# Output tiles of 16 steps x 8 samples, finished inside a sequential scan

### What does this kernel compute?

```python
def _L1_cond_ref(x, t_emb, W_in, W_conv, b_conv, ln_g, ln_b, W_xproj, W_dt, b_dt, A_log, D, W_out):
    xr, gate = jnp.split(x @ W_in.T, 2, axis=-1)
    xr = xr + t_emb[:, None, :]
    ...                                     # causal convolution of 4 taps, silu
    xn = (xc - mu) / jnp.sqrt(var + 1e-05) * ln_g + ln_b
    Bm, Cm, dt = jnp.split(xn @ W_xproj.T, 3, axis=-1)
    dt = jnp.tanh(dt @ W_dt.T + b_dt) * 0.01
    A = -jnp.tanh(A_log)
    Ad = 1.0 + dt * A
    Bd = Bm * jnp.minimum(jnp.linalg.norm(xn, axis=-1, keepdims=True), 1.0)
    def step(h, inputs):
        ad, bd, xt, ct = inputs
        h = jnp.clip(h * ad[:, :, None] + bd[:, :, None] * xt[:, None, :], -10.0, 10.0)
        yt = jnp.einsum('bd,bdh->bh', ct, h)
        return (h, yt)
    _, ys = jax.lax.scan(step, h0, (Ad..., Bd..., xn..., Cm...))
    y = ys.transpose(1, 0, 2) + D * xn
    return y * jax.nn.silu(gate) @ W_out.T
```

### What does the change do?

An output tile is now 16 steps of all 8 samples. The read-outs of these 16 steps accumulate in one PSUM bank: each of the four groups of four steps uses columns of C shifted by 8 inside its 32, with zeros elsewhere, so that the tile ends with 128 useful rows, ordered (k, g, b) for step 4g + k. It is copied with the bias, gets D * xn, is transposed, gated and multiplied with W_out in the following 16 steps, on the same engines as before; only the last tile is made after the scan, with its sum and its gate on VectorE. `y_d` is gone; xn is stored to `xn_d` by SyncE's queue while the parts of x are made, and loaded back by tile. `xst` and `bst` hold 2 x 16 steps and not 2 x 8 (the first buffer is filled in two halves), the store of B's second half moves to after step 32 of the scan, and the loops over rounds are unrolled.

```diff
-CH = 8
+RS = 16
+R = S // RS
+RG = RS // 4
+ZR = 8
+CW = 32 * (RS + 1)
...
-        y_d = nc.dram_tensor("y_d", (S, B, C), F32, kind="Internal").ap()
+        xn_d = nc.dram_tensor("xn_d", (S, B, C), F32, kind="Internal").ap()
...
-        cst = sb("cst", [P, 2, CH, 32])
-        xst = sb("xst", [P, 2, CH, C], BF16)
-        bst = sb("bst", [P, 2, CH, P], BF16)
-        yb = sb("yb", [P, 2, CH // 4, C])
+        cst = sb("cst", [P, 2, CW])
+        mask4 = sb("mask4", [P, 4, 40])
+        xst = sb("xst", [P, 2, RS, C], BF16)
+        bst = sb("bst", [P, 2, RS, P], BF16)
...
# SyncE, in store_parts
+                        sp.wait_ge(s["xn_ready"], b * HALVES + (t + 1))
+                        sp.dma_start(xn_d[t * P:(t + 1) * P, b, :], xc[:, b * HALVES + t, :])\
+                          .then_inc(s[f"xn_out{t}"], 16)
...
# SyncE, loads and stores of the scan
-            load_x(0, 0)
-            load_x(1, 1)
+            load_x(0, 0, RS // 2, "ld_xf")
             sp.wait_ge(s["bd_out0"], 16 * (len(PAIRS) + 3))
-            load_b(0, 0)
-            load_b(1, 1)
-            store_b(1)
-            sp.wait_ge(s["bd_out1"], 16 * (len(PAIRS) + 3))
...
-            for par in range(2):
-                sp.wait_ge(s[f"yst{par}"], (FIRST_TILE - 1) * 64)
...
+            load_b(0, 0, RS // 2, "ld_bf")
+            load_x(0, RS // 2, RS // 2, "ld_x0")
+            load_b(0, RS // 2, RS // 2, "ld_b0")
+            load_x(1, RS, RS, "ld_x1")
+            load_b(1, RS, RS, "ld_b1")
+            sp.wait_ge(s["yb_done"], 1)
+            load_xn(0)
+            load_xn(1)
+
+            for i in range(R):
+                if i >= 2:
+                    store_out(i - 2)
+                if i >= 1 and i + 1 < R:
+                    load_xn(i + 1)
+                if i + 2 < R:
+                    if i + 2 == R // 2:
+                        sp.wait_ge(s["bd_out1"], 16 * (len(PAIRS) + 3))
+                    sp.wait_ge(s["u_done"], (i + 1) * RS)
+                    load_x(i % 2, (i + 2) * RS, RS, f"ld_x{i % 2}")
+                    load_b(i % 2, (i + 2) * RS, RS, f"ld_b{i % 2}")
+                if i == 1:
+                    store_b(1)
...
# GpSimd
+            scale_xn(0)
+            for i in range(1, R):
+                r = i - 1
+                pool.wait_ge(s["y_taken"], r + 1)
+                pool.wait_ge(s["dx_ready"], r + 1)
+                nc.gpsimd.tensor_tensor(ytk[:, r % 2, :], ytk[:, r % 2, :], xtk[:, r % 2, :], ALU.add)\
+                    .then_inc(s["ysum_ready"], 1)
+                if i + 1 < R:
+                    pool.wait_ge(s["y_done"], i * RG)
+                    fill_c(i + 1)
+                pool.wait_ge(s["yt_taken"], r + 1)
+                if r >= 1:
+                    pool.wait_ge(s["o_done"], r)
+                for c in range(CT):
+                    ins = nc.gpsimd.tensor_tensor(yg[:, c, :].rearrange("p (b g k) -> p b g k", b=B, g=RG),
+                                                  yT[:, c, :].rearrange("p (k g b) -> p b g k", k=4, g=RG),
+                                                  gate_by_tile[:, r, c], ALU.mult)
+                ins.then_inc(s["yg_ready"], 1)
+                scale_xn(i)
...
# ScalarE
+            for i in range(1, R):
+                take_y(i - 1)
+                if i >= 2:
+                    take_out(i - 2)
+                take_yt(i - 1)
+            take_out(R - 2)
+            take_x1(R - 1)
+            take_out(R - 1)
...
# TensorE
+            def y_steps(i, g):
+
+                pe.wait_ge(s["z_ready"], i * RS + 4 * g + 4)
+                if g == 0:
+                    pe.wait_ge(s["cst_ready"], i + 1)
+                    if i >= 2:
+                        pe.wait_ge(s["y_taken"], i - 1)
                 for k in range(4):
...
+                    ins = mm(bank[4 + i % 2][32 * k:32 * k + 32, :], cst[:, i % 2, 32 * (4 * g + k):32 * (4 * g + k) + 32],
+                             zst[(4 * g + k) % ZR], start=g == 0, stop=g == RG - 1, skip_group_check=True)
                 ins.then_inc(s["y_done"], 1)
...
+            u_steps(0)
+            for i in range(R):
+                for g in range(RG):
+                    G = i * RG + g
+                    if G + 1 < R * RG:
+                        u_steps(G + 1)
+                    y_steps(i, g)
+                    if i >= 1:
+                        if g == 1:
+                            tile_transpose(i - 1)
+                        elif g == 3:
+                            tile_out(i - 1, 0)
+                        elif g == 0 and i >= 2:
+                            tile_out(i - 2, 1)
+            tile_out(R - 2, 1)
+            tile_transpose(R - 1)
+            tile_out(R - 1, 0)
+            tile_out(R - 1, 1)
...
# VectorE, after the last step
+            r = R - 1
+            dve.wait_ge(s["y_done"], R * RG)
+            dve.wait_ge(s["dx_ready"], R)
+            v.scalar_tensor_tensor(ytk[:, r % 2, :], bank[4 + r % 2][:, :], ybias[:, r:r + 1], xtk[:, r % 2, :],
+                                   ALU.add, ALU.add).then_inc(s["ysum_ready"], 1)
+            dve.wait_ge(s["yt_done"], R)
+            dve.wait_ge(s["o_done"], r)
+            for c in range(CT):
+                ins = v.tensor_tensor(yg[:, c, :].rearrange("p (b g k) -> p b g k", b=B, g=RG),
+                                      bank[6][:, c * P:(c + 1) * P].rearrange("p (k g b) -> p b g k", k=4, g=RG),
+                                      gate_by_tile[:, r, c], ALU.mult)
+            ins.then_inc(s["yg_ready"], 1)
```

More of the change, by code:

```diff
@@ L196, in build @@
         l1.close()
-        ytk = sb("ytk", [P, 4, C])
-        ysum = sb("ysum", [P, 2, C])
+        ytk = sb("ytk", [P, 2, C])
+        xtk = sb("xtk", [P, 2, C])
         yT = sb("yT", [P, CT, P])
-        yg = sb("yg", [P, 2, CT, P])
+        yg = sb("yg", [P, CT, P])
         x1s = sb("x1s", [P, HT, P])
         ob = sb("ob", [P, 2, H])
+        zring = sb("zring", [P, ZR - 1, C])
+        zst = [zring[:, j, :] for j in range(ZR - 1)] + [zlast[:, :]]
+        gate_by_tile = gateT[:, :, :].rearrange("p c (b r g k) -> p r c b g k", b=B, r=R, g=RG)
+        x1_by_tile = xres[:, :, :].rearrange("p c (b r t) -> p r c b t", b=B, r=R)
+        xn_by_tile = xn_d.rearrange("(r g k) b c -> r k g b c", r=R, g=RG)
+        out_by_tile = out.rearrange("b (r t) h -> r b t h", r=R)
         names = """ld_first ld_rest ld_w ld_x ld_l1 ld_c zfill vec_own pool_own const_pool wsq_ready dcsum dc_done rt_in
@@ L284, in _, with load_x, load_b @@
             bd_v = bd_d[0:KU * S * P].rearrange("(k t c) -> k t c", t=S, c=P)
-            def load_x(par, ch):
+            def load_x(slot, first, count, name):
                 at = 0
                 for run in (3, 2, 1):
-                    sp.dma_start(xst[at:at + run * B, par, :, :],
-                                 xs_d[0:run, :, bass.ds(ch * CH, CH), :].rearrange("k b t c -> (k b) t c"))\
-                      .then_inc(s[f"ld_x{par}"], 16)
+                    sp.dma_start(xst[at:at + run * B, slot, first % RS:first % RS + count, :],
+                                 xs_d[0:run, :, first:first + count, :].rearrange("k b t c -> (k b) t c"))\
+                      .then_inc(s[name], 16)
                     at += run * B
-            def load_b(par, ch):
-                sp.dma_start(bst[0:KU, par, :, :], bd_v[:, bass.ds(ch * CH, CH), :]).then_inc(s[f"ld_b{par}"], 16)
+            def load_b(slot, first, count, name):
+                for lo, hi in ((0, KX), (KX, KU)):
+                    sp.dma_start(bst[lo:hi, slot, first % RS:first % RS + count, :],
+                                 bd_v[lo:hi, first:first + count, :]).then_inc(s[name], 16)
             def store_b(t):
@@ L341, in _ @@
-            with sp.Fori(0, FIRST_TILE - 1) as i:
-                round_of(i, None)
-            for par in range(2):
-                sp.wait_ge(s[f"yst{par}"], (FIRST_TILE - 1) * 64)
[L345 to L360, removed]
+            load_b(0, 0, RS // 2, "ld_bf")
@@ L363, in _ @@
+            store_out(R - 2)
+            store_out(R - 1)
+            for t in range(2):
+                sp.wait_ge(s[f"o_out{t}"], (R // 2) * 16)
         @block.gpsimd
@@ L408, in _ @@
             pool.wait_ge(s["c_ready"], 1)
[L410 to L414, removed]
-                    .then_inc(s["cst_ready"], 1)
[L417 to L439, removed]
@@ L443, in _ @@
[L443 to L452, removed]
@@ L453, in _, with fill_c @@
[L453 to L458, removed]
+            def fill_c(i):
+                rows = cst[:, i % 2, :].rearrange("p (g q) -> p g q", q=136)[:, :, 0:128]
+                rows = rows.rearrange("p g (k q) -> p g k q", q=32)[:, :, :, 0:B]
+                nc.gpsimd.tensor_tensor(rows, cP[:, i * RS:(i + 1) * RS].rearrange("p (g k) -> p g k", k=4)
+                                        .unsqueeze(3).broadcast_to([P, RG, 4, B]),
```

(162 more changed lines are left out.)

110 lines of the change are left out of this document (24 added, 86 removed).

### What does the profiler show before the change?

One profiled execution on the slowest core, in us unless ns is written; L12 is line 12 of the kernel. 1 busy time (PEld: TensorE's weight loads), 2 busy tenths in 40 slices (PEclk: granted clock), 3 DMA queues, 4 the chain that ended last, 5 costly groups with the idle time before them and its releaser, 6 DMA issues.

```text
span 701.9 us, 10046 instructions
## 1 busy us (share of the span) xinstructions
PE 505.5 (72%) x3232; PEld 292.8 (42%) x3232; DVE 500.8 (71%) x820; ACT 262.5 (37%) x513; POOL 129.7 (18%) x136
## 2 busy tenths in 40 slices
PE   3657888788888878899992000077777759899888
PEld 3545546365564624689882000011111113233367
DVE  2825858668595775466666897279999979899942
ACT  2315454545545343266763647012212213223211
POOL 5302112020120200150000236103131103222200
PEclk9858999999999998999995555579999989999999
DMA  9745271634607250030000134645445545555441
GB/s 354 232 73 100 37 135 20 119 67 70 121 18 134 47 91 1 2 159 21 1 1 0 67 112 150 102 72 107 100 96 100 101 98 120 117 126 129 105 150 53
DMA packets 44902, 65.06 MB, mean 93 GB/s; under 512 B 19536, under 2 KB 34256, under 8 KB 41152
## 3 DMA queue, kind: packets, MB, share of 16 engines
q1 hardware_dynamic: 41520, 59.26, 37.8%
q0 software_dynamic: 784, 3.15, 1.1%
q10 hardware_dynamic: 2560, 2.16, 0.9%
HBM read 41.88 MB, written 22.61 MB: 92 GB/s over the span
## 4 chain that ended last, share of the span: by engine, by line
DVE 34%; PE 30%; ACT 15%; DMA 11%; issue 5%; SPq 2%; POOL 2%; DVEq 0%; ACTq 0%
DVE zst L1363 19%; ACT ex L529 7%; PE bank L707 7%; DVE acc L1225 5%; DMA bst<-bd_d 4%; PE bank L726 4%; DMA qst<-mT 3%; DVE mx L1165 3%; ACT acc L569 2%; PE bank L763 2%; PE bank L955 2%; PE bank L965 2%; PE bank L1051 2%; PE bank L736 2%; PE bank L746 2%
## 5 line engine op out<-in xcount | busy, mean ns | idle before, releaser
L1363 DVE CUSTOM_DVE_ANT_0 zst<-zst,bank,hi 128x512 f32<-128x512 f32 x256 | 191.5, 748 | 33.6 <-PE bank L955 25.0
L955 PE MATMUL bank<-xst,bst 128*128 128x512 bf16 x256 | 87.6, 402 | 94.1 <-DMA bst<-bd_d 61.5
L637 ACT ACTIVATE yb<-bank,ybias 128x512 f32<-128x512 f32 x64 | 44.0, 687 | 177.2 <-PE bank L965 166.8
L955 PEld LDWEIGHTS bank<-xst,bst 128*128 128x128 bf16 x256 | 24.7, 98 | 177.3 <-DVE zst L1363 110.7
L1165 DVE TENSOR_REDUCE mx<-bank 128x2 f32<-128x512 f32 x128 | 80.0, 685 | 22.5 <-PE bank L726 21.6
L529 ACT ACTIVATE ex<-bank 128x512 f32<-128x512 f32 x128 | 66.4, 619 | 41.4 <-PE bank L736 22.2
L965 PE MATMUL bank<-zst,cst 128*32 128x512 f32 x512 | 70.0, 619 | 0.7 <-DVE zst L1363 0.7
L1183 DVE TENSOR_TENSOR esum<-ex 128x1024 f32<-128x1024 f32 x32 | 39.1, 1223 | 39.4 <-ACT ex L529 39.4
L1225 DVE SCALAR_TENSOR_TENSOR acc<-xrp,wcv,acc 128x256 f32<-128x256 f32 x96 | 40.1, 481 | 29.3 <-ACT acc L569 28.7
L867 PE MATMUL bank<-xres,win 128*128 128x256 f32 x256 | 57.6, 382 | 1.2 <-ACT gateT L574 0.7
L707 PE MATMUL bank<-xnT,w 128*128 128x256 f32 x192 | 52.3, 422 | 4.8 <-ACT xnT L476 4.8
(11 more groups left out here) (169 smaller groups left out, 690.6 us busy)
## 6 DMA issues: line engine op xcount, KB each, us to landing
qk_d<-part SPq DMA_DIRECT2D x64, 96.0 KB, 2.5
xs_d<-xpart SPq DMA_DIRECT2D x16, 384.0 KB, 2.6
xst<-xs_d SPq DMA_DIRECT2D x32, 192.0 KB
xst<-xs_d SPq DMA_DIRECT2D x32, 128.0 KB
y_d<-yb SPq DMA_DIRECT2D x128, 32.0 KB
ytk<-y_d SPq DMA_DIRECT2D x16, 256.0 KB, 3.6
bst<-bd_d SPq DMA_DIRECT2D x32, 102.0 KB
qst<-qk_d SPq DMA_DIRECT2D x8, 384.0 KB, 4.6
```

The source lines that it names most:

```text
L637: nc.scalar.activation(yb[:, par, g, :], bank[4 + n % 2][:, :], ACT.Identity, bias=ybias[:, bass.ds(i * (2 * CH // 4) + n, 1)]).then_inc(s ...
L955: mm(bank[k][:, :], bst[:, par, step, :], xst[:, par, step, :], start=True, stop=True)\
L1363: v._custom_dve(bass.dve_ops.TENSOR_ADD_SAT, out=zst[:, t % ZR, :], in0=zst[:, (t - 1) % ZR, :], in1=bank[t % 4][:, :], s0=hi[:, t:t + 1], ...
```

### What were the times without the change?

| what | value |
|---|---|
| time, median of three (lowest, highest) | 706.46 us (705.04, 708.86) |
| profiled execution: time, span | 703.65 us, 701.9 us |
| TensorE busy | 505.5 us (72%) |
| VectorE busy | 500.8 us (71%) |
| ScalarE busy | 262.5 us (37%) |
| GpSimd busy | 129.7 us (18%) |
| step of the scan on VectorE (L1363) | 256 of 748 ns, 191.5 us; idle before them 33.6 us |
| chain that ended last | VectorE 34%, TensorE 30%, ScalarE 15%, DMA 11% |
| DMA | 65.06 MB, mean 93 GB/s |

### Faster or slower?

The kernel now needs 3.2% less time.

| | before | after |
|---|---|---|
| median of four, same session (lowest to highest) | 707.66 us (705.04 to 709.6) | 684.01 us (680.94 to 686.8) |
| ratio | 1 | 0.968, 95% interval 0.965 to 0.971 |
| profiled execution: time, span | 703.65, 701.9 us | 684.64, 682.8 us |
| first step of the scan starts | 458.9 us | 454.6 us |
| scan, first step to end of the last | 209.4 us | 217.4 us |

The kernel is 23.7 us faster by the medians. In the two profiled executions it is 19.1 us, and that splits into three parts: the scan starts 4.3 us earlier, lasts 8.0 us longer, and 22.8 us less follow it. The forecast had the scan 1.6 us shorter; that it got longer is the find of this study.

A forecast was written before the change was run, and what follows sets the result against it. VectorE's recurrence was taken to set the pace where the change acts, with TensorE keeping ahead. From 706.5 us: tail 24 less, y-store wait 4.6 less, start 2.5 less, tile work 3 more, giving 678.4 us, range 671 to 688.

The forecast's parts named there:

- The tail: After the scan's last step: only the last tile remains, about 9.5 us instead of 33.6, so 24 us less.
- the second half of the tile before the last: At the end, ahead of the last tile: the half tile in front, priced with hops at 1.2 us.
- A sum of 0.8 us on VectorE: Last tile behind the scan: one VectorE sum with bias, priced at 0.8 us of the 9.5.
- The standstill near step 144: Scan from 560 to 580 us, only 20 steps start: loads wait for y stores to drain; 4.6 us less.
- The start: Before the scan: first bst load, 8.4 us in the chain, has one xst chunk ahead, not two; 2.5 us less.
- The added stores of xn: Before the scan: they come while DMA is at most half busy, so they were counted as hidden.
- Tile work in the whole scan: Tile work fills the whole scan, not its second half: 0.03 us more a step for about 120 steps, 3 us more.
- Inputs in chunks of 16 steps: Input loads during the scan: the prediction has no term for their larger chunks.
- The strongest rival: Scan: copy, GpSimd sum and gate 2 us late per tile stop u in 15 tiles; 30 us more, about 708; slower 0.02.

### Why the prediction held, and which of its terms missed

**The main cause.** The kernel is faster because the ten output tiles that stood behind the scan are now made inside it, and y no longer goes through DRAM first. From the last step to the end it took 33.6 us before and takes 10.8 after, 22.8 us less; the measured gain is 23.7 us. With eight of these ten tiles left out of the kernel before, and nothing else changed, it took 688.4 us against 704.7 (ratio 0.976, interval 0.969 to 0.983), with 15.3 us behind the last step. How much of the rest is owed to y's way through DRAM no run parted.

**Forecast and measurement.** Forecast were 678.4 us and a range of 671 to 688; measured were 684.0 us. The sum was a gain of 28.1 us; the medians give 23.7 and the two profiled executions 19.1. The measured time lies within the range, but not each step of the reasoning held. Term by term, in those two executions:

- The tail: forecast 24 us less, measured 22.8. The end was priced at 9.5 us and takes 10.8: the second half of the tile before the last, put at under 1.2 us with hops, takes 2.4, and from the last copy to the end it is 3.1 us, not 2.2. A sum of 0.8 us on VectorE that was counted is hidden behind that half tile.
- The standstill near step 144, where the first tile load and the drain of the y stores came ahead of the next inputs: forecast 4.6 us less, measured 5.2 (4.6 and 0.6 in the two pauses). The forecast gave all of it to the drain. SyncE had waited only 1.5 us for the stores; the bst load behind the tile load then took 8.4 us. After the change there are no y stores, but a tile load of the same 256 KB still stands ahead of the next inputs in each round but the first, and VectorE has no pause there but the 0.38 us of a tile. Which of these changes took the wait away no run parted.
- The start, where one chunk of xst and not two stands ahead of the first bst load: forecast 2.5 us, measured 4.1 to 4.3. Moving only the second xst chunk behind the first bst load, in the kernel before, gave 1.9 us of it, in one execution. The mechanism is a part of it; the term was too small, and what gave the rest was not separated. The added stores of xn, counted as hidden, were: VectorE's last cast ahead of the scan starts at 442.7 us, 442.9 before.
- Tile work in the whole scan: forecast 3 us more, measured 1.3. The tile work paused VectorE for 3.7 us before, and for 5.0 after, in thirteen pauses of 0.38 us.
- Inputs in chunks of 16 steps: forecast nothing, without a reason given, measured 12.5 us more. This is the step that failed. The prediction saw that one chunk less stood ahead of the first bst load, and went no further down the queue. Behind it came 1 MB for steps 16 to 31 and 0.5 MB of xn for two tiles, and behind those the third chunk, asked for only after u of step 15 and waited for whole. It took 21.1 us to land. VectorE stood still for 4.4 us at step 16, 5.9 at step 32, and 2.2 more behind that, because TensorE had fallen to half clock and its next matmuls took 1.9 us and not 1.0.

**What the runs showed of that step.** With the same buffers and the same bytes, but fill and reload in halves of 8 steps, both waits are gone and the kernel takes 673.3 us against 704.7: ratio 0.957 (interval 0.950 to 0.964), where the change has 0.968 (0.965 to 0.971). Its scan takes 205.9 us, not 217.4. With the reloads alone in halves the wait at step 32 is gone (678.0 against 708.1); with the fill alone in halves the one at step 16 (681.0 against 708.1). With xn not loaded at all the wait at step 32 is gone too (677.0 against 704.7). So the reload of a 16-step chunk was late by less than either remedy brings: asked for eight steps, 6.3 us, earlier and waited for by halves, or 0.5 MB less ahead of it.

**Why it held all the same.** Leaving 12.5 us out and yet missing the median by only 5.6 us is in part luck. Between the profiled executions the gain fell 9.0 us short of the forecast: 12.5 us left out and 1.2 us too much for the tail, made good by the start, tile and stall terms, which were too cautious by 1.7, 1.7 and 0.6 us, with 0.7 us more on that side that these terms do not cover. And the forecast started from the median of 706.5 us, where the profiled execution of the kernel before took 703.65, 2.8 less, and the changed kernel's median is 0.6 below its profiled execution: 9.0 - 2.8 - 0.6 = 5.6. The strongest rival, TensorE held up by ScalarE's copies and GpSimd's gate at every tile, did not come: the gate takes 2.1 us a tile, just above the estimate of 1.3 to 2, neither engine is among those that TensorE waited for from the scan's first step on, and it waited for a gate only at the very end, where VectorE makes it (1.0 us).

### What carries over to other kernels?

A buffer twice as deep isn't twice the slack if it is also filled and waited for in pieces twice as large: keep the depth, and give each half its own loads and its own semaphores. When a change alters what is queued before a loop starts, follow the queue for the first two or three rounds, with bytes and the moment each must be there; an even steady state says nothing about them. Work that stands behind a sequential loop is worth its chain until another path ends last: eight tiles at 2.6 us each gave 18.3 us and not 21. Inside the loop it costs only what the fullest stretch of the in-order engine cannot take: here 5.0 us in thirteen pauses.

### What did the runs show of the hardware?

- A standstill costs more than itself. In 6.5 us without a matmul the granted clock went to 1.2 GHz, and behind it eight read-outs took 1.86 us against 1.00 and four matmuls of W_out 1.83 against 1.06; VectorE lost another 1.9 us.
- A high DMA share went with few bytes: 0.82 at 98 GB/s from 454 to 467 us, when loads of inputs and of xn were all that was queued, and 0.90 at 98 GB/s from 484 to 490 us, when the stores of B's second half ran too. In the first fortieth of the program the same kernel moved 353 GB/s. Why these transfers are slow was not tested.
- The same load, asked for at the same moment behind the same bytes, took 21.1 us with the chunk ahead of it in one piece and 17.1 us with it in two, in one execution each.
